# Attention weighing with the turned probabilities as stationary operand, and a new order of the programs

## The chip, the cores and the metric

The kernel runs on all eight NeuronCores of one Trainium2 chip. Each core computes one of the eight sequences of the batch; nothing is exchanged between cores. The time is that of the slowest core, in microseconds of device time, and the median of several runs is quoted. The engines of a core are TensorE (PE; PEld is its weight load), VectorE (DVE), ScalarE (ACT), GpSimd (POOL) and SyncE (SP), which issues transfers.

## The reference

A sequence has 512 tokens of 128 numbers. Three layers follow one another, all in fp32. The first and the last take a normed input, multiply it with the cosine and with the sine of a 128x128 matrix of angles, and add half the magnitude to the residual. The middle one is a transformer layer with 16 heads of 8 numbers, a rotary embedding, a causal window of 128 keys back, and a gated hidden layer of 352.

```python
x = x + 0.5 * spectral(layernorm(x))          # sqrt((x cos W)^2 + (x sin W)^2)
y = layernorm(x)
h = y + attention(layernorm(y) * g1 + b1)     # mask: j <= i and i - j <= 128
x = x + h + (silu(n @ w1) * (n @ w3)) @ w2    # n = layernorm(h) * g2 + b2
x = x + 0.5 * spectral(layernorm(x))
```

## The kernel before

The program is written engine by engine. Each engine has a list of steps, and the order in which they are called is written out by hand at the end of the engine's block. Steps on different engines are tied by semaphores alone, so an engine executes its list strictly in that order, and a step that waits holds up everything behind it.

The 512 tokens are four tiles of 128 (index t). Queries are cut into 16 blocks of 32, and the blocks into five groups g: (0-3), (4-6), (7-9), (10-12), (13-15). The 16 heads are four quads of four heads (index i). In group g and quad i the steps are:

- `mask(g, i)` writes the window's corners into PSUM bank i and `score(g)` adds the scores: for each block 128 rows (four heads by 32 queries) and 160 keys;
- `maximum(g, i)` on VectorE takes the negated row maxima. In 14 of the 20 cases `shift(g, i)` on TensorE adds them to the scores and `exp(g, i)` on ScalarE takes one exponential of 480 columns. In the six cases of `OFFSET` the maxima are the bias of three exponentials of 160 columns (`exp_blocks`), with no `shift`;
- `turn(g, i)` on VectorE transposes the probabilities in squares of 32 into `prob_T`, whose partitions are then four heads by 32 keys.

The values stand in `v_heads`, block diagonal: 36 columns per quad and block of 32 keys, 8 numbers and a column of ones for each of four heads. `weigh(u)` (u = 2g + a, two quads at a time) multiplies them as the stationary operand with up to four blocks of `prob_T` as the moving one. Its sums land in `OUT_BANK` as heads by queries. `o_copy(t)` on ScalarE collects a tile of them in SBUF and `weighedT(t)` on TensorE turns them back into queries by heads. Then, tile by tile: `normalise` (reciprocal and product, VectorE), `attn_T` (transposing matmul and a ScalarE copy), `project_out`, `residual`, `h_stats_`, `h_ln` and `h_exp`, `norm2`, `normed2T`, `hidden` and `hidden_gate`, `clamp_up`, three ScalarE steps for the sigmoid (`sigmoid_exp`, `sigmoid_ln`, `sigmoid_out`), `weight_up`, `gate`, `project_down`, `sum_x2`, and the last spectral layer (`turned_x2`, `spectral_2`, `square_2`, `power_2`, `mag2_ln`, `mag2_exp`, `x3_`). `values(k)` computes the values with small matmuls whose outputs go to four partition quarters in turn. `keep_warm(n, bank)` issues n matmuls of bf16 identities whose results nobody reads.

All ScalarE activations are recorded at line 344 of the kernel, in a helper; they are told apart by their tiles. One fp32 matmul of the code is two instructions in the profile.

## Time and profile before

| | us |
|---|---|
| median of 3 runs (66.79 to 66.85) | 66.82 |
| the profiled execution | 66.77 |
| its span, slowest of eight cores (64.7 to 65.0) | 65.0 |
| TensorE busy in the span | 56.8 |
| VectorE busy | 48.9 |
| ScalarE busy | 48.1 |
| GpSimd busy | 17.7 |

The span goes from the first to the last instruction of the core that took longest; the profiled execution's own time is 1.8 us longer. Busy times of engines overlap. All times in what follows are counted from the span's start.

### The profile page before, as it was taken

What the parts mean: (1) busy time and instruction counts of PE and PEld (TensorE: products, weight loads), DVE (VectorE), ACT (ScalarE), POOL (GpSimd) and SP (SyncE); (2) the same over time, 40 slices, a digit from 0 to 9 for tenths busy, and PEclk for the clock granted to TensorE, in tenths of its full rate; (3) what the DMA queues carried; (4) which work ended last, traced back from release to release, by engine and by line L of the source; (5) the groups of instructions that cost most, each with busy time, mean ns of one, the idle gap of its engine ahead of it and who ended that gap; (6) DMA issues with size and microseconds to landing.
All of it is one profiled execution on the core that took longest, in us unless ns stands there. A gap on an engine that the chain in (4) does not pass through costs nothing.

```text
span 65.0 us, 1883 instructions; the slowest of 8 cores (64.7 to 65.0 us)
## 1 busy us (share of the span) xinstructions
PE 56.8 (87%) x727; PEld 41.5 (64%) x727; DVE 48.9 (75%) x132; ACT 48.1 (74%) x148; POOL 17.7 (27%) x38
## 2 busy tenths in 40 slices
PE   0899999897999999999989999999988999998400
PEld 0325655455776677578858748899967898975100
DVE  1239075499899989959998995999947888897440
ACT  2514998888399999996924963499288699999940
POOL 5600052610580357204000004000087209134000
PEclk9999999999999999999999999999999999999965
DMA  0558992000000000000000000000000000000121
GB/s 0 179 144 102 410 364 76 0 0 0 5 15 0 0 0 10 0 0 10 0 0 0 10 0 0 0 0 10 0 0 0 0 0 0 0 10 0 40 69 52
DMA packets 1720, 2.45 MB, mean 38 GB/s; under 512 B 176, under 2 KB 1200, under 8 KB 1712
## 3 DMA queue, kind: packets, MB, share of 16 engines
q1 hardware_dynamic: 1568, 2.07, 10.8%
q10 hardware_dynamic: 144, 0.26, 1.2%
q8 instruction: 6, 0.10, 0.7%
q14 instruction: 2, 0.02, 0.1%
HBM read 2.07 MB, written 0.26 MB: 36 GB/s over the span
## 4 chain that ended last, share of the span: by engine, by line
PE 54%; ACT 29%; DVE 7%; issue 4%; POOL 1%; POOLq 0%; DVEq 0%; ACTq 0%
PE ps L1031 9%; PE ps L997 8%; PE ps L894 8%; ACT sig L344 6%; ACT prob L344 6%; PE ps L1008 5%; ACT mag L344 5%; PE ps L944 5%; PE ps L899 3%; PE ps L1049 3%; ACT ln_var L344 2%; ACT rstd L344 2%; ACT sq L344 2%; PE ps L957 2%; PE ps L1069 2%
## 5 line engine op out<-in xcount | busy, mean ns | idle before, releaser
L733 DVE STREAM_TRANSPOSE prob_T<-prob 128x480 f32<-128x480 f32 (+1 forms) x20 | 12.4, 659 | 0.1
L1031 PE MATMUL ps<-prob_T,v_heads 128*36 128x96 f32 (+3 forms) x256 | 9.9, 227 | 0.1
L894 PE MATMUL ps<-ident_b 128*128 128x512 bf16 x21 | 8.3, 484 | 1.9 <-POOL ident_b L252 1.9
L1031 PEld LDWEIGHTS ps<-prob_T,v_heads 128*36 128x36 f32 x256 | 8.9, 113 | 1.7 <-issue 1.3
L723 DVE TENSOR_REDUCE nmax<-ps 128x3 fp32r<-128x480 f32 (+1 forms) x14 | 8.8, 659 | 0.5 <-PE ps L997 0.5
L344 ACT ACTIVATE prob<-ps 128x480 f32<-128x480 f32 (+1 forms) x14 | 7.8, 584 | 1.6 <-PE ps L1008 1.5
L344 ACT ACTIVATE prob<-ps,nmax_offset 128x160 f32<-128x160 f32 x18 | 5.8, 399 | 2.5 <-DVE nmax_offset L723 2.5
L344 ACT ACTIVATE ln_var<-mv,const_col 128x1 f32<-128x1 f32 (+1 forms) x17 | 4.7, 289 | 2.3 <-DVE mv L648 2.2
L1008 PE MATMUL ps<-nmax,ident_r 128*128 128x480 f32 (+1 forms) x14 | 6.1, 459 | 0.0
L303 POOL TENSOR_SCALAR n<-h,mv,rstd 128x128 f32<-128x128 f32 x2 | 1.6, 792 | 16.6 <-ACT rstd L344 16.6
L997 PE MATMUL ps<-rope,q_heads 32*128 32x160 f32 (+4 forms) x128 | 5.6, 304 | 0.3 <-ACT q_heads L344 0.3
L997 PEld LDWEIGHTS ps<-rope,q_heads 32*128 32x128 f32 x128 | 4.4, 185 | 1.7 <-issue 0.9
L944 PE MATMUL ps<-n1T,qkv_sb 128*128 128x128 f32 (+1 forms) x24 | 4.5, 324 | 0.2 <-ACT n1T L344 0.2
L723 DVE TENSOR_REDUCE nmax_offset<-ps 128x3 f32<-128x480 f32 x6 | 3.9, 651 | 1.0 <-PE ps L997 1.0
L894 PEld LDWEIGHTS ps<-ident_b 128*128 128x128 bf16 x21 | 2.4, 117 | 3.4 <-POOL ident_b L252 1.9
L298 POOL TENSOR_SCALAR y<-x,mv,rstd 128x128 f32<-128x128 f32 x4 | 3.2, 793 | 3.6 <-ACT rstd L344 3.6
L344 ACT ACTIVATE q_heads<-rope,qkv_sb 128x128 f32<-128x128 f32 (+1 forms) x11 | 4.1, 452 | 0.0
L944 PEld LDWEIGHTS ps<-n1T,qkv_sb 128*128 128x128 f32 x24 | 3.3, 190 | 0.9 <-ACT n1T L344 0.7
L1069 PE MATMUL ps<-n2T,late_sb 128*128 128x128 f32 x24 | 3.6, 288 | 0.0
L976 PE MATMUL ps<-corner,ident_b 128*128 128x192 bf16 x16 | 3.2, 253 | 0.4 <-ACT prob L344 0.3
L1086 PE MATMUL ps<-late_sb,gated 128*128 128x128 f32 x24 | 3.5, 284 | 0.0
L344 ACT ACTIVATE v_heads<-ps,qkv_sb 128x256 f32<-128x256 f32 x8 | 3.5, 515 | 0.0
(102 smaller groups left out, 120.4 us busy)
## 6 DMA issues: line engine op xcount, KB each, us to landing
late_sb<-late SPq DMA_DIRECT2D x1, 640.0 KB, 5.9
cos_sin<-tables SPq DMA_DIRECT2D x1, 512.0 KB, 4.1
qkv_sb<-qkv SPq DMA_DIRECT2D x1, 358.0 KB, 4.2
raw<-angles ACTq DMA_DIRECT2D x1, 256.0 KB, 3.4
out<-x SPq DMA_DIRECT2D x4, 64.0 KB, 1.6
xt<-x SPq DMA_DIRECT2D x2, 64.0 KB, 3.2
xt<-x SPq DMA_DIRECT2D x1, 128.0 KB, 3.2
```

Source lines behind the costliest of these rows:

```text
L298: g.tensor_scalar(y[:, t], x1[:, t], mv[:, 1, t, 0:1], rstd[:, 1, t:t + 1], ALU.subtract, ALU.mult).then_inc(y_ready, 1)
L344: return nc.scalar.activation(*a, **k)
L723: v.tensor_reduce((nmax_offset if (g, i) in OFFSET else nmax)[:, g, i, 0:n], SCORE_BANK[i][:, 0:n * cs].rearrange("p (j c) -> p j c", c=cs ...
L733: v.transpose(dst, src).then_inc(turned, 1)
L894: mm(bank.rearrange("p (b n) -> p b n", b=4), ident_b[:, :], ident_b[:].unsqueeze(1).to_broadcast([P, 4, P]), start=True, stop=True)
L944: ins = mm(PROJ_BANK[k][i][:, at + m * n:at + (m + 1) * n], weights, n1T[:, cols(k)], start=True, stop=True)
L976: mm(corners(bank, n), ident_b[:, :], corner[:].unsqueeze(1).to_broadcast([P, n, 2, BQ]), start=True, stop=True, skip_group_check=True)
L997: ins = mm(SCORE_BANK[i][:, (m + 1) * cs - keys:(m + 1) * cs], q_heads[part, j].rearrange("p c n -> p (c n)"), rope[part, 1, low:low + key ...
L1008: mm(SCORE_BANK[i][:, 0:n * cs].rearrange("p (j c) -> p j c", c=cs), ident_r[:, :], nmax[:, g, i, 0:n].unsqueeze(2).to_broadcast([P, n, cs ...
L1031: ins = mm(dst, v_heads[:, j, 2 * a + b, :], turned_blocks(2 * a + b, col, high - low), start=(j == first), stop=True, skip_group_check=True)
L1069: ins = mm(CHAIN_BANK[t][:, c * P:(c + 1) * P], w1[:, c * P:(c + 1) * P], n2T[:, tile_cols(t)], start=True, stop=True)
L1086: ins = mm(CHAIN_BANK[t][:, 0:P], gated[:, t, c * P:(c + 1) * P], w2[:, c * P:(c + 1) * P], start=(c == 0), stop=(c == CHUNKS - 1))
```

## The change

The probabilities become the stationary operand and the values the moving one. For a tile, a quad, a block j of queries and a block of keys, one matmul has 32 stationary columns (queries) and 36 moving ones (values and ones), and writes the 32 partitions of block j. The sums of a tile land as queries by heads, in the layout that `normalise` reads. `weigh` now goes by tile and quad, `weighedT`, `o_copy`, `o_sb` and their semaphores go, and the tiles' chain of banks is another. There are 280 of these matmuls (40 for tile 0, 80 for each other tile) where there were 128, and 8 for `weighedT`. The six cases of `OFFSET` stay as they were.

```diff
-        CHAIN_BANK = (Y, TURN_BANK, S0, S2)
+        CHAIN_BANK = (OUT_BANK, TURN_BANK, Y, S0)
...
             def normalise(t):
-                dve.wait_ge(oT_mm, t + 1)
+                dve.wait_ge(weighed, QUADS * (t + 1))
...
-            def weigh(u):
-
-                g, a = divmod(u, 2)
...
-                for j in range(first, blocks[-1] + 1):
-                    low, high = max(j, blocks[0]), min(j + 4, blocks[-1]) + 1
-                    col = low * WIN + (j - low + 4) * BQ
-                    to = 2 * P * a + BQ * (SLOT[g] + low - blocks[0])
-                    for b in range(2):
-                        dst = OUT_BANK[2 * BQ * b:2 * BQ * b + VC, to:to + BQ * (high - low)]
-                        ins = mm(dst, v_heads[:, j, 2 * a + b, :], turned_blocks(2 * a + b, col, high - low), start=(j == first),
-                                 stop=True, skip_group_check=True)
-                ins.then_inc(pv_done, 1)
+            def weigh(t, i):
+
+                pe.wait_ge(turned, QUADS * LAST_GROUP[t] + i + 1)
...
+                blocks = range(TJ * t, TJ * (t + 1))
+                for r in range(TJ + 1):
+                    for j in blocks:
+                        key = j - TJ + r
+                        if key >= 0:
+                            part = slice(BQ * (j % TJ), BQ * (j % TJ + 1))
+                            at = j * WIN + r * BQ
+                            ins = mm(CHAIN_BANK[t][part, VC * i:VC * (i + 1)], prob_T[:, i, at:at + BQ], v_heads[:, key, i, :],
+                                     start=(key == max(j - TJ, 0)), stop=(r == TJ), skip_group_check=True)
+                ins.then_inc(weighed, 1)
```

`LAST_GROUP` is (0, 2, 3, 4): tile t is weighed when the last group with queries of it has been turned. All five engines' lists are ordered anew. The parts of the tiles' chains now stand among the attention groups earlier, and there are 29 filler matmuls in place of 21 (three instead of five stand ahead of the first scores, nine stand in the stage of group 2, three near the end).

On VectorE, the stretch of groups 3 and 4 before, from the normalisation of tile 1 on (`rden`, `attn`), up to the residual of tile 2:

```order
L738 RECIPROCAL rden<-ps 128x16
L741 TENSOR_TENSOR attn<-ps,rden 128x128
L723 TENSOR_REDUCE nmax_offset<-ps 128x3
L723 TENSOR_REDUCE nmax<-ps 128x3
L723 TENSOR_REDUCE nmax_offset<-ps 128x3
L723 TENSOR_REDUCE nmax<-ps 128x3
L733 STREAM_TRANSPOSE prob_T<-prob 128x480 x2
L760 TENSOR_SCALAR up<-ps 128x384
L733 STREAM_TRANSPOSE prob_T<-prob 128x480 x2
L747 TENSOR_TENSOR h<-ps,y 128x128
L644 BN_STATS st<-h 128x6
L648 BN_AGGR mv<-st 128x2
```

And VectorE now, in group 4, from its first maximum to the statistics of tile 2 behind the last transposition:

```order
L703 TENSOR_REDUCE nmax_offset<-ps 128x3
L703 TENSOR_REDUCE nmax<-ps 128x3
L703 TENSOR_REDUCE nmax_offset<-ps 128x3
L718 RECIPROCAL rden<-ps 128x16
L721 TENSOR_TENSOR attn<-ps,rden 128x128
L713 STREAM_TRANSPOSE prob_T<-prob 128x480
L745 TENSOR_TENSOR weighted<-ps,up 128x384
L703 TENSOR_REDUCE nmax<-ps 128x3
L727 TENSOR_TENSOR h<-ps,y 128x128
L713 STREAM_TRANSPOSE prob_T<-prob 128x480 x3
L624 BN_STATS st<-h 128x6
L628 BN_AGGR mv<-st 128x2
```

Before, the residual and statistics of tile 1 came behind the last transposition; now those of tile 1, and the normalisation, the weighting and the residual that belong to tiles 2 and 0, stand ahead of it.

On ScalarE, groups 3 and 4 before, from the first exponentials of group 3 (`prob`):

```order
L344 ACTIVATE prob<-ps,nmax_offset 128x160 x3
L344 ACTIVATE prob<-ps 128x480
L344 ACTIVATE prob<-ps,nmax_offset 128x160 x3
L344 ACTIVATE prob<-ps 128x480
L344 ACTIVATE o_sb<-ps 128x2x96
L344 ACTIVATE o_sb<-ps 128x2x32
L344 ACTIVATE ln_var<-mv,const_col 128x1
L344 ACTIVATE rstd<-ln_var 128x1
L344 ACTIVATE attnT<-ps 128x128
L344 ACTIVATE prob<-ps,nmax_offset 128x160 x3
L344 ACTIVATE n2T<-ps,qkv_sb 128x128
L344 ACTIVATE prob<-ps 128x480
```

The same place on ScalarE now, from group 3's first exponentials to those of group 4:

```order
L335 ACTIVATE prob<-ps,nmax_offset 128x160 x3
L335 ACTIVATE n2T<-ps,qkv_sb 128x128
L335 ACTIVATE attnT<-ps 128x128
L335 ACTIVATE prob<-ps 128x480
L335 ACTIVATE prob<-ps,nmax_offset 128x160 x3
L335 ACTIVATE prob<-ps 128x480
L335 ACTIVATE sig<-up 128x384
L335 ACTIVATE sig<-sig,const_col 128x384
L335 ACTIVATE ln_var<-mv,const_col 128x1
L335 ACTIVATE rstd<-ln_var 128x1
L335 ACTIVATE prob<-ps,nmax_offset 128x160 x3
L335 ACTIVATE sig<-sig 128x384
```

The copies of `o_sb` are gone; `normed2T(0)` and `attn_T(1)` stand between exponentials of group 3, and the sigmoid of tile 0 is among those of group 4.

## Rows read from the trace of the kernel before

**Rows 1.** The page: TensorE's granted clock in 40 slices, tenths of full.

```profile
PEclk9999999999999999999999999999999999999965
```

**Rows 2.** VectorE by stretch: start and end, length, busy (instructions), granted clock, DMA.

```profile
16.60:46.10 29.50, 27.37 (x52) 1.00 0.01 3
```

**Rows 3.** ScalarE after the last exponential, same columns.

```profile
45.30:62.60 17.30, 14.87 (x49) 0.99 0.02 5
```

**Rows 4.** The chain that ended last, attention stage: start, us, what.

```profile
33.28 1.03 PE ps L997 x24
...
38.62 1.03 PE ps L997 x24
```

**Rows 5.** VectorE in order of time: start, us, what, idle before it and releaser.

```profile
34.33 0.66 DVE L723 TENSOR_REDUCE nmax_offset<-ps 128x3 f32<-128x480 f32 x1 [0.30 <-PE ps L997]
34.90 0.65 DVE L723 TENSOR_REDUCE nmax<-ps 128x3 fp32r<-128x480 f32 x1
...
38.51 0.25 DVE L644 BATCH_NORM_STATS2 st<-h 128x6 f32<-128x128 f32 x1
38.79 0.18 DVE L648 BATCH_NORM_AGGREGATE mv<-st 128x2 f32<-128x6 f32 x1
...
40.28 0.26 DVE L738 RECIPROCAL rden<-ps 128x16 f32<-128x16 f32 x1 [0.74 <-PE ps L1049]
...
44.80 1.24 DVE L733 STREAM_TRANSPOSE prob_T<-prob 128x480 f32<-128x480 f32 x2
```

**Rows 6.** The chain that ended last, the tail.

```profile
47.47 0.45 ACT o_sb L344 x2
...
47.96 0.68 PE ps L1049 x4
...
48.66 0.27 DVE rden L738
...
48.96 0.30 DVE attn L741
...
49.30 0.33 PE ps L899
...
51.58 0.46 ACT n2T L344
...
62.61 0.35 DVE x L678
```

**Rows 7.** `values` (L957): a stretch with matmul and load busy; one matmul's duration.

```profile
24.60:25.50 0.90, 0.76 (x64) 0.65 (x64) 1.00 0.09 18
```

```profile
L957 PE MATMUL ps<-qkv_sb,n1T x128: 196/196/217, 17.9 to 25.2; 128*32 128x32 f32 x128
```

**Rows 8.** The removed `weigh` (L1031), one stretch, same columns.

```profile
28.80:30.00 1.20, 1.05 (x28) 0.97 (x28) 1.00 0.00 0
```

**Rows 9.** All of the removed `weigh` (L1031), the page's group.

```profile
L1031 PE MATMUL ps<-prob_T,v_heads 128*36 128x96 f32 (+3 forms) x256 | 9.9, 227 | 0.1
```

**Rows 10.** Instructions on `o_sb`: TensorE busy, its loads, ScalarE busy.

```profile
sum 46.40, PE 2.66 PEld 2.09 ACT 1.74; mean PE 1.33 PEld 1.04 ACT 0.87
```

**Rows 11.** VectorE by form: count, busy us and mean ns, idle before.

```profile
L765 DVE TENSOR_TENSOR weighted<-ps,up 128x384 f32<-128x384 f32 x4 | 2.2, 544 | 0.0
...
L747 DVE TENSOR_TENSOR h<-ps,y 128x128 f32<-128x128 f32 x4 | 1.1, 268 | 0.0
```

**Rows 12.** ScalarE by form after 45.3, same columns.

```profile
L344 ACT ACTIVATE sig<-sig,const_col 128x384 f32<-128x384 f32 x4 | 2.4, 608 | 0.0
L344 ACT ACTIVATE sig<-up 128x384 f32<-128x384 f32 x4 | 2.1, 535 | 0.4 <-DVE up L760 0.4
...
L344 ACT ACTIVATE ln_var<-mv,const_col 128x1 f32<-128x1 f32 x7 | 2.0, 290 | 1.2 <-DVE mv L648 1.2
...
L344 ACT ACTIVATE attnT<-ps 128x128 f32<-128x128 f32 x2 | 0.6, 278 | 0.0
```

**Rows 13.** ScalarE in order of time.

```profile
12.69 0.51 ACT L344 ACTIVATE mag<-mag,const_col 128x256 f32<-128x256 f32 x1 [0.29 <-POOL mag L276]
...
36.15 0.57 ACT L344 ACTIVATE prob<-ps 128x480 f32<-128x480 f32 x1 [0.16 <-PE ps L1008]
```

More of the change, by code:

```diff
@@ L43 @@
 NG = len(GROUPS)
-SLOT = (0, 4, 0, 4, 0)
-PIECES = (((0, 4, 0),), ((4, 3, 0), (0, 1, 3)), ((1, 2, 0), (4, 2, 2)), ((6, 1, 0), (0, 3, 1)))
-COMPLETE = (2, 6, 8, 10)
+LAST_GROUP = tuple(max(g for g, blocks in enumerate(GROUPS) if blocks[0] < TJ * (t + 1)) for t in range(TILES))
 POOL_NORMS, POOL_GATES, POOL_POWERS = 2, 2, 2
@@ L549, in _ @@
             spread_values(0, 3)
+            y_exp(2)
             split_heads(2, 0)
@@ L552, in _ @@
             split_heads(2, 2)
-            y_exp(0)
-            y_exp(1)
             exp(1, 0)
-            split_heads(2, 3)
             exp(1, 1)
@@ L559, in _ @@
             exp(1, 3)
+            split_heads(2, 3)
             spread_values(1, 0)
-            spread_values(1, 1)
-            spread_values(1, 2)
-            o_copy(0)
-            spread_values(1, 3)
-            y_exp(2)
+            attn_T(0)
             exp_blocks(2, 0)
@@ L569, in _ @@
             exp(2, 3)
-            attn_T(0)
+            spread_values(1, 1)
+            spread_values(1, 2)
+            h_ln(0)
+            h_exp(0)
+            spread_values(1, 3)
             exp_blocks(3, 0)
+            normed2T(0)
+            attn_T(1)
             exp(3, 1)
@@ L574, in _ @@
             exp(3, 3)
-            o_copy(1)
-            h_ln(0)
-            h_exp(0)
-            attn_T(1)
+            sigmoid_exp(0)
+            sigmoid_ln(0)
+            h_ln(1)
+            h_exp(1)
             exp_blocks(4, 0)
-            normed2T(0)
+            sigmoid_out(0)
+            normed2T(1)
+            attn_T(2)
             exp(4, 1)
-            o_copy(2)
             exp_blocks(4, 2)
             exp(4, 3)
-            sigmoid_exp(0)
-            h_ln(1)
-            h_exp(1)
-            o_copy(3)
-            sigmoid_ln(0)
-            attn_T(2)
-            normed2T(1)
-            sigmoid_out(0)
-            attn_T(3)
             h_ln(2)
@@ L596, in _ @@
             sigmoid_exp(1)
+            sigmoid_ln(1)
+            attn_T(3)
             normed2T(2)
+            turned_x2(0)
+            sigmoid_out(1)
             h_ln(3)
             h_exp(3)
-            sigmoid_ln(1)
-            sigmoid_out(1)
+            x2_ln(0)
+            square_2(0)
+            sigmoid_exp(2)
             normed2T(3)
-            sigmoid_exp(2)
-            turned_x2(0)
             sigmoid_ln(2)
             sigmoid_out(2)
+            mag2_ln(0)
+            x2_exp(0)
+            turned_x2(1)
             sigmoid_exp(3)
@@ L807, in _ @@
             maximum(0, 1)
+            maximum(0, 2)
             rotate_both()
-            maximum(0, 2)
             maximum(0, 3)
@@ L824, in _ @@
             turn(1, 3)
+            normalise(0)
             maximum(2, 0)
@@ L828, in _ @@
             maximum(2, 3)
-            normalise(0)
+            residual(0)
             turn(2, 0)
+            h_stats_(0)
             turn(2, 1)
@@ L835, in _ @@
             maximum(3, 1)
+            normalise(1)
             maximum(3, 2)
+            turn(3, 0)
             maximum(3, 3)
-            turn(3, 0)
+            clamp_up(0)
+            residual(1)
             turn(3, 1)
-            residual(0)
+            h_stats_(1)
             turn(3, 2)
-            h_stats_(0)
             turn(3, 3)
-            normalise(1)
             maximum(4, 0)
@@ L882, in _ @@
             power_2(2)
+            x3_(1)
             power_2(3)
-            x3_(1)
             x3_(2)
@@ L1151, in _ @@
             score(2)
-            weigh(2)
-            weighedT(0)
+            keep_warm(1, X)
+            attn_T(0)
+            keep_warm(3, X)
             shift(2, 1)
-            weigh(3)
+            project_out(0)
+            mask(3, 0)
+            keep_warm(1, X)
+            mask(3, 1)
             shift(2, 3)
-            attn_T(0)
-            mask(3, 0)
-            mask(3, 1)
+            keep_warm(1, X)
+            weigh(1, 0)
             mask(3, 2)
```

222 lines of the change are left out of this document (98 added, 124 removed).

## The prediction

> **What bounds the kernel now.** First the span by engine and stage. TensorE's granted clock is full (2.4 GHz) in every slice from the first to near the end [rows 1]; a slower clock is no cost here. Over the attention stage, from the first row maximum (16.6) to the end of the last transposition of probabilities (46.04), VectorE is busy 27.37 of 29.50 us [rows 2]. So in that stage 2.13 us of VectorE time is all that better timing could recover. After the last exponential ScalarE takes over: 14.87 busy of 17.30 us [rows 3].
>
> Next the chain that ended last. In the attention stage it goes round once per group: the scores of one group begin at 33.28 and of the next at 38.62, 5.34 us apart [rows 4]; one group's maxima, exponentials and transpositions pass in that time. VectorE's own list shows how nearly it is bound too: it waits 0.30 for a group's scores at 34.33, and 0.74 at 40.28 for the transposed sums of tile 1 [rows 5]. ScalarE and VectorE share this stage; what is put on VectorE there lengthens it once the waits are used.
>
> The tail in the chain: the last transposition of probabilities ends at 46.04 [rows 5]. Then come the last `weigh`, `o_copy(3)` (0.45), `weighedT(3)` (0.68), `normalise(3)` (48.66 to 49.26). From 51.58 the chain is ScalarE's queue without a break, until the last `x3_` on VectorE, which begins at 62.61 and takes 0.35 [rows 6]. It ends at 62.96. The tail is thus 46.04 to 62.96, 16.9 us: 3.2 to the end of `normalise(3)` at 49.26, and 13.7 from there.
>
> The profiled execution took 66.77 us, of which 65.0 is the span; the median of the runs is 66.82. I sum against 66.77.
>
> **The price of the new matmuls.** A `weigh(t, i)` for tiles 1 to 3 has 20 matmuls, 40 instructions in fp32, each with 32 stationary columns of probabilities and 36 moving columns, and successive ones write four different partition quarters. The trace has nearly this form: `values`, 128*32 by 128x32, also going round four quarters. Its 64 weight loads take 0.65 us, 10.2 ns each [rows 7]. Scaled by 36/32 that is 11.4 ns, and 40 take **0.46 us**. The other bound is the form that is removed: 28 instructions, stationary values, in 0.97 us of loads, 35 ns each [rows 8], which would make 1.4 us of the 40. The new form is nearest to `values` in shape and in quarters, so I take 0.46. Tile 0 has half as many per quad. All 560 instructions then cost about 14 x 0.46 = 6.4 us of TensorE instead of the 9.9 of the removed ones [rows 9]. `weighedT` and `o_copy` go as well, 2.7 us of TensorE and 1.7 of ScalarE [rows 10].
>
> The row shows a new small matmul instruction every 10 ns. The Trainium skill (TensorE: Matmul & The Clock Gate, Wait — 56ns, not 53.3ns?) says that start to start never drops below about 25 ns however few columns move. By it 40 instructions would take 1.0 us instead of 0.46, 14 us of TensorE in all instead of 6.4. The 64 rows here run below that floor, which speaks against it where quarters alternate.
>
> **Change part by part.**
>
> *Head of the tail.* Before, two `weigh` of 28 with a copy and a transposing matmul between the last probabilities and `normalise(3)`: 3.2 us. After, only `weigh(3, 3)` waits for the last transposition (one quad each): 0.05 handover + 0.46 + about 0.2 until the result is out + 0.25 behind the statistics and clamp that stand before `normalise(3)` on VectorE + 0.6 for `normalise(3)` = 1.6 [rows 6, 7]. **-1.6.** The 0.2 is the 196 ns that one matmul of `values` takes [rows 7]; the 0.25 is an estimate: statistics and clamp, some 0.43 + 0.55 of VectorE, run beside 0.72 of weighing.
>
> *Work moved ahead of the last transposition, on VectorE.* `residual(1)`, `h_stats_(1)`, `normalise(2)`, `weight_up(0)` and `residual(2)` now stand before it; 0.27 + 0.43 + 0.55 + 0.54 + 0.27 = 2.06 us [rows 5, 11]. `normalise(0)`, `residual(0)` and `h_stats_(0)` are merely earlier. Against this stand the 2.13 us of waits [rows 2]. The wait of 0.74 for `weighedT(1)` goes (there is none), as does that of 0.30, since the scores of a group are ready before VectorE is done. A new wait of about 0.25 comes: `normalise(1)` is third behind the scores of group 3 and needs three quads, 3 x 0.46 + 0.2 = 1.6 us after these scores, while the two maxima ahead of it take 1.2. I credit 1.15 of the 2.13. **+0.9.** Bounds: nothing recovered, +2.06; all recovered, -0.07.
>
> *ScalarE queue in the tail.* From `normalise(3)` to the end 13.7 us. Work of ScalarE that stood in this stretch and is ahead of it now: `sigmoid_exp(1)` and `sigmoid_ln(1)`, 0.54 + 0.61, and the pair for tile 2's norm, 0.29 for the logarithm and an estimated 0.2 for the short exponential behind it [rows 12]: 1.6 us. I credit 0.6 of it, because tile 3's own chain (norm, two hidden matmuls, three activations, down, turn, square, power, two more) is mostly latency and will stand where the queue stood, and `attn_T(3)` is now behind the two sigmoid steps. **-0.6.** Bounds: nothing, if latency rules; -1.6, if all of it counts.
>
> *ScalarE in groups 3 and 4.* `normed2T(0)` and `attn_T(1)` now stand before `exp(3, 1)`. Before, that ran at 36.15 [rows 13]. `normalise(1)` will end about 36.4; transposition 0.33 [rows 6] and copy 0.28 [rows 12] put `exp(3, 1)` at 37.1, 0.95 later. Behind it are `exp(3, 3)`, the masks and `score(4)`, which end about 40.5 instead of 39.65. VectorE, from 34.3 on, has four maxima at 0.57 from start to start, four transpositions at 0.6, a normalisation 0.55, a clamp of about 0.54, a residual 0.27, statistics 0.43 and the wait of 0.25 [rows 5, 11]: 6.7 us, until 41.0. So 0.5 of cover remains and the delay costs nothing. In group 4 `sigmoid_out(0)`, `normed2T(1)`, `attn_T(2)` stand before `exp(4, 1)`; VectorE has `turn(4, 0)`, `weight_up(0)`, `maximum(4, 3)`, `residual(2)` meanwhile (0.6 + 0.54 + 0.57 + 0.27, 2 us). Zero as well.
>
> *Front.* `y_ln(0)` and `y_exp(0)` move ahead of the first `split_heads`; the first falls in a wait of 0.29 [rows 13], the other costs up to 0.2 of ScalarE, of which I take nothing, since `mag` of unit 2 is waited for there too; bound +0.2. The rest of the new order up to 28.9 only fills waits: VectorE's sum up to the end of `turn(1, 3)` is unchanged.
>
> *Filler matmuls.* 29 instead of 21. Nine stand in the stage of group 2. Three ahead of `shift(2, 1)` take 0.65 us and end about when the maximum for it is done, so they hide; without that cover, +0.65.
>
> *DMAs.* None added or removed; outputs follow `x3_` as before.
>
> **Sum:** 66.77 + 0.9 - 1.6 - 0.6 = 65.5. I add 0.1 for handovers that hand work misses: **65.6 us**.
>
> **The rivals.**
>
> *The tail shortens fully.* All 1.6 of ScalarE's relief counts, and the middle recovers more waits: 63.9 to 64.9 us. For it: ScalarE is the unbroken chain for 11 us. Against: the per-tile chain has some two dozen handovers.
>
> *Nothing changes.* The work moved ahead costs 1.6 of its 2.06 us and the queue gives nothing: 66.77 + 1.6 - 1.6, 66.6 to 66.9. For it: new waits could replace the 0.30 and 0.74. Against: both came from work that is gone or has moved.
>
> *ScalarE blocks its exponentials (slower).* The place: `exp(3, 1)` behind `attn_T(1)`, and `exp(4, 1)` behind `attn_T(2)`. The price: each 1 us late beyond the cover. It decides when `exp(3, 1)` starts more than 0.5 us later than 37.1: VectorE then idles before group 4, and again in it. Two such stalls of 0.8 each: 65.6 + 1.6 = 67.2, range 66.9 to 67.6. For it: the cover is thin. Against: three of the waits that caused it are gone.
>
> *The weighing is slower than `values`.* Midway between the two rows, 11.4 and 35, an instruction takes 23 ns and a quad 0.92, 0.46 more. Three quads before `normalise(1)` give +1.4, `normalise(2)` past its slack some +0.5, the last quad +0.46: 65.6 + 2.3 = 67.9 us; at the full 35 ns over 70. For it: successive passes accumulate on the same sums, which `values` does not do. Against: everything else of the form is that of `values`. The floor of about 25 ns that the Trainium skill states (TensorE: Matmul & The Clock Gate, Wait — 56ns, not 53.3ns?) would lead to this case.
>
> **How the numbers follow.** Forecast (65.0 to 66.4) 0.55; full tail 0.15; nothing 0.07; blocked exponentials 0.13; slow weighing 0.10. The range 64.2 to 67.2 holds the forecast, most of the full tail, nothing, and half of the blocked case, about 0.82. A measurement tells 0.2% (0.13 us) from no change. Faster: 0.55 + 0.15 = 0.70; within 0.2%: 0.07; slower: 0.13 + 0.10 = 0.23.
>
> **What the profile after will show.** The loads of one `weigh` of tile 1 to 3 in 0.43 to 0.55 us. The last transposition ending near 46.9. VectorE with under 1.2 us idle in its attention stage. `exp(3, 1)` near 37.1. `normalise(3)` done 1.6 us after the last transposition; the last `x3_` near 61.9. I am wrong if a quad takes over 0.8 us, if VectorE waits over 0.5 us for the scores of group 4, or if the granted clock falls below full in the tail, where fewer matmuls are left.

## The result and the profile after

| | before | after |
|---|---|---|
| median, us | 66.81 (4 runs, 66.73 to 66.85) | 66.12 (4 runs, 65.87 to 66.22) |
| ratio to before, 95% interval | | 0.9887 [0.9858, 0.9916] |
| profiled execution, us | 66.77 | 66.22 |
| its span, slowest core | 65.0 | 64.4 |

The change gained 0.7 us; 65.6 was predicted, a gain of 1.2. Some executions of some kernels below are slow ones, with a lower granted clock on one die, and every ratio here is of the fast executions alone. The page of the kernel after first: TensorE's granted clock by slice, the new `weigh` (L1010) as matmuls and as weight loads, and the queue that brings instructions to the engines.

```profile
PEclk9999999999999999999999999999999999999998
q8 instruction: 8, 0.13, 0.8%
L1010 PE MATMUL ps<-v_heads,prob_T 128*32 128x36 f32 x560 | 7.4, 202 | 1.0 <-issue 1.0
L1010 PEld LDWEIGHTS ps<-v_heads,prob_T 128*32 128x32 f32 x560 | 6.3, 110 | 3.0 <-issue 1.9
```

The clock is full, as it was [rows 1]. The 560 instructions take 6.3 to 7.4 us where the removed form took 9.9 [rows 9]. "issue" is idle time for which the profile shows no releaser; it comes up again below. Now the attention stage, one row per group, cut at the first row maximum of each group, the last row at the end of the last transposition; the columns are start and end, length, busy us and instructions of TensorE, its weight loads, VectorE, ScalarE and GpSimd, granted clock, DMA.

```profile
16.80:24.00 7.20, 7.04 (x124) 5.12 (x126) 6.87 (x11) 5.91 (x19) 3.81 (x6) 1.00 0.02 5
24.00:30.00 6.00, 5.96 (x181) 4.09 (x182) 5.24 (x10) 4.25 (x10) 2.28 (x3) 1.00 0.02 5
30.00:35.30 5.30, 4.88 (x89) 2.89 (x92) 5.17 (x11) 4.61 (x14) 0.81 (x2) 1.00 0.00 0
35.30:41.50 6.20, 5.69 (x232) 4.54 (x233) 6.10 (x14) 4.93 (x14) 1.21 (x2) 1.00 0.02 5
41.50:47.87 6.37, 5.27 (x193) 4.51 (x183) 5.86 (x14) 3.90 (x11) 1.79 (x2) 1.00 0.02 5
16.80:47.87 31.07, 28.85 (x776) 21.15 (x778) 29.23 (x59) 23.59 (x66) 9.90 (x13) 1.00 0.02 4
```

The same cuts of the kernel before:

```profile
16.60:23.50 6.90, 6.88 (x117) 5.00 (x114) 6.68 (x12) 5.74 (x17) 3.15 (x5) 1.00 0.02 5
23.50:28.90 5.40, 5.26 (x132) 3.88 (x132) 4.73 (x8) 5.27 (x15) 2.18 (x3) 1.00 0.01 3
28.90:34.30 5.40, 5.13 (x94) 4.08 (x93) 5.08 (x10) 3.38 (x11) 0.79 (x1) 1.00 0.02 3
34.30:40.80 6.50, 6.45 (x115) 4.83 (x115) 5.66 (x14) 3.75 (x12) 0.79 (x1) 1.00 0.01 3
40.80:46.05 5.25, 5.25 (x91) 4.76 (x87) 5.18 (x11) 4.12 (x13) 0.00 (x0) 1.00 0.01 3
```

The reader is to see three things. Groups 0 and 1, which I had priced at nothing, are longer by 0.3 and 0.6; from exact starts of the maxima it is 0.92 together. (VectorE's busy time in them rises by 0.7, 0.5 of which is `normalise(0)`, which stood in group 2 and now runs in the wait for that group's scores.) Groups 2 and 3 are shorter by 0.1 and 0.3. Group 4 is longer by 1.1. TensorE, busy in all of it before, idles 1.1 us there; VectorE, busy 5.18 of 5.25 before, is busy 5.86 of 6.37.

**Where the time of group 1 went.** TensorE in order of time in the kernel after, from the shifts of group 1 to the scores of group 2 (L977; L874 are fillers, L956 masks, L988 shifts):

```profile
25.69 0.71 PE L1010 MATMUL ps<-v_heads,prob_T 128*32 128x36 f32 x40
...
26.37 0.45 PE L988 MATMUL ps<-nmax,ident_r 128*128 128x480 f32 x1
...
27.12 0.47 PE L988 MATMUL ps<-nmax,ident_r 128*128 128x480 f32 x1
...
28.08 0.59 PE L874 MATMUL ps<-ident_b 128*128 128x512 bf16 x2
...
28.90 1.10 PE L977 MATMUL ps<-rope,q_heads 32*128 32x160 f32 x24
```

The same place in the kernel before:

```profile
25.70 0.68 PE L1008 MATMUL ps<-nmax,ident_r 128*128 128x480 f32 x2
26.30 0.76 PE L1031 MATMUL ps<-prob_T,v_heads 128*36 128x128 f32 x16
...
27.81 1.10 PE L997 MATMUL ps<-rope,q_heads 32*128 32x160 f32 x24
```

Before, the last two shifts of group 1 ran back to back from 25.70, and the weighing came behind them. After, `weigh` of tile 0 stands between the shifts, so the last begins at 27.12, its exponential ends at 28.2, and masks and three fillers follow before the scores at 28.90, 1.09 later than before.

**Where the time of group 4 went.** Weight loads of `weigh` in three stretches: tile 1's three quads, tile 2's, and tile 3's.

```profile
35.22 1.18 PEld L1010 LDWEIGHTS ps<-v_heads,prob_T 128*32 128x32 f32 x120 [0.17 <-DVE prob_T L713]
41.23 0.72 PEld L1010 LDWEIGHTS ps<-v_heads,prob_T 128*32 128x32 f32 x72 [0.17 <-DVE prob_T L713]
43.03 0.55 PEld L1010 LDWEIGHTS ps<-v_heads,prob_T 128*32 128x32 f32 x48 [1.08 <-issue]
47.72 1.18 PEld L1010 LDWEIGHTS ps<-v_heads,prob_T 128*32 128x32 f32 x120
```

The first and the last take 9.8 ns an instruction. The middle one stops for 1.08 us in the midst of a step that has no wait inside it; I call this the pause. All eight cores show this pause, of 0.8 to 1.2 us in the loads and 0.7 to 1.1 in the matmuls, and at the same instruction: the matmul rows from the start of the span to it are 722.

```profile
0.00:42.00 42.00, 36.62 (x722) 24.14 (x723) 32.79 (x86) 31.12 (x90) 13.18 (x31) 1.00 0.18 52
```

VectorE in order of time shows what the pause holds up: `normalise(2)` at 43.73 waits 0.47, the only wait of VectorE over 0.1 us in group 4. So the 1.1 by which the group grew are this wait and 0.7 more of VectorE's busy time. The rows further down are the head of the tail.

```profile
43.73 0.26 DVE L718 RECIPROCAL rden<-ps 128x16 f32<-128x16 f32 x1 [0.47 <-PE ps L1010]
...
47.23 0.64 DVE L713 STREAM_TRANSPOSE prob_T<-prob 128x480 f32<-128x480 f32 x1
...
49.06 0.26 DVE L718 RECIPROCAL rden<-ps 128x16 f32<-128x16 f32 x1 [0.36 <-PE ps L1010]
49.35 0.29 DVE L721 TENSOR_TENSOR attn<-ps,rden 128x128 f32<-128x128 f32 x1
```

**The tail.** The last transposition ends at 47.87 and `normalise(3)` at 49.64: 1.77 us where it was 3.2 [rows 6]. From there the last `x3_` ends at 62.37: 12.73 where it was 13.7. The chain that ended last:

```profile
46.93 0.86 PE ps L1050 x6
47.80 1.22 PE ps L1010 x103
...
62.02 0.35 DVE x L658
```

And TensorE over that piece:

```profile
46.90:54.60 7.70, 7.70 (x168) 6.91 (x167) 5.98 (x19) 5.73 (x18) 2.69 (x5) 1.00 0.01 4
```

Before, this chain was ScalarE's queue from 51.58 on [rows 6]. Now TensorE has no gap from 46.9 to 54.6, on every core, and the chain runs through it without a break up to 54.58, while ScalarE is busy 5.73 of 7.70 us. The bound of the first half of the tail has moved.

### The profile page after: what moved, and what is told of

It is laid out like the page before. It is cut to its first block, busy times and chain, and to the rows that moved or that the text cites. A ratio compares the mean times of both kernels' runs of the same rounds, so it can differ in the third digit from the quotient of the medians.

```text
span 64.4 us, 2463 instructions; the slowest of 8 cores (63.8 to 64.4 us)
## 1 busy us (share of the span) xinstructions
PE 53.3 (83%) x1023; PEld 37.5 (58%) x1023; DVE 48.8 (76%) x132; ACT 47.4 (74%) x141; POOL 17.6 (27%) x38
## 4 chain that ended last, share of the span: by engine, by line
PE 48%; DVE 19%; ACT 17%; issue 6%; DMA 5%; DVEq 0%
PE ps L1010 9%; PE ps L977 8%; DMA raw<-angles 5%; PE ps L988 5%; PE ps L1050 5%; PE ps L924 5%; DVE nmax L703 5%; ACT mag L335 4%; DVE nmax_offset L703 3%; PE ps L1031 3%; DVE prob_T L713 3%; PE ps L1044 2%; PE ps L937 2%; ACT sq L335 2%; PE ps L956 2%
## 5 line engine op out<-in xcount | busy, mean ns | idle before, releaser
L874 PE MATMUL ps<-ident_b 128*128 128x512 bf16 x29 | 10.7, 446 | 1.9 <-POOL ident_b L243 1.9
L1010 PE MATMUL ps<-v_heads,prob_T 128*32 128x36 f32 x560 | 7.4, 202 | 1.0 <-issue 1.0
L1010 PEld LDWEIGHTS ps<-v_heads,prob_T 128*32 128x32 f32 x560 | 6.3, 110 | 3.0 <-issue 1.9
L988 PE MATMUL ps<-nmax,ident_r 128*128 128x480 f32 (+1 forms) x14 | 6.5, 464 | 0.7 <-DVE nmax L703 0.5
L977 PE MATMUL ps<-rope,q_heads 32*128 32x160 f32 (+4 forms) x128 | 5.6, 304 | 0.5 <-ACT q_heads L335 0.5
L874 PEld LDWEIGHTS ps<-ident_b 128*128 128x128 bf16 x29 | 3.1, 112 | 4.2 <-POOL ident_b L243 1.9
L977 PEld LDWEIGHTS ps<-rope,q_heads 32*128 32x128 f32 x128 | 4.4, 185 | 1.6 <-DVE rope L692 0.6
L924 PE MATMUL ps<-n1T,qkv_sb 128*128 128x128 f32 (+1 forms) x24 | 4.6, 324 | 0.3 <-ACT n1T L335 0.3
L924 PEld LDWEIGHTS ps<-n1T,qkv_sb 128*128 128x128 f32 x24 | 3.5, 190 | 1.4 <-ACT n1T L335 1.0
L304 POOL TENSOR_TENSOR gated<-weighted,sig 128x384 f32<-128x384 f32 x2 | 2.0, 996 | 8.2 <-ACT sig L335 5.1
L988 PEld LDWEIGHTS ps<-nmax,ident_r 128*128 128x128 f32 x14 | 2.7, 193 | 2.2 <-DVE nmax L703 1.6
L1050 PEld LDWEIGHTS ps<-late_sb,gated 128*128 128x128 f32 x24 | 3.0, 193 | 1.1 <-DVE gated L750 1.0
L956 PE MATMUL ps<-corner,ident_b 128*128 128x192 bf16 x16 | 3.3, 251 | 0.4 <-ACT prob L335 0.2
```

The source lines that it names most:

```text
L304: g.tensor_tensor(gated[:, t], weighted[:, t], sig[:, t], ALU.mult).then_inc(gated_pool, 1)
L874: mm(bank.rearrange("p (b n) -> p b n", b=4), ident_b[:, :], ident_b[:].unsqueeze(1).to_broadcast([P, 4, P]), start=True, stop=True)
L924: ins = mm(PROJ_BANK[k][i][:, at + m * n:at + (m + 1) * n], weights, n1T[:, cols(k)], start=True, stop=True)
L956: mm(corners(bank, n), ident_b[:, :], corner[:].unsqueeze(1).to_broadcast([P, n, 2, BQ]), start=True, stop=True, skip_group_check=True)
L977: ins = mm(SCORE_BANK[i][:, (m + 1) * cs - keys:(m + 1) * cs], q_heads[part, j].rearrange("p c n -> p (c n)"), rope[part, 1, low:low + key ...
L988: mm(SCORE_BANK[i][:, 0:n * cs].rearrange("p (j c) -> p j c", c=cs), ident_r[:, :], nmax[:, g, i, 0:n].unsqueeze(2).to_broadcast([P, n, cs ...
```

## The experiments

Theory 1 had been formed from these rows: the new weighing and the tail gain about 2.4 us, the order ahead of group 2 loses 0.9 of it, and group 4 loses more, through the pause or through VectorE's added work. The rivals were that the form of weighing itself brings the difference in the groups, and that VectorE's sum does. Gaps below are between the first maxima of successive groups, and "tail" is from the end of the last transposition to that of the last `x3_`. In the tail, cores of one run agree within about 0.03 us where the clock is held.

**The weighing alone.** Before's order on all engines; `weigh(u)`, `o_copy` and `weighedT` are replaced.

```diff
-            weigh(6)
+            weigh(2, 0)
+            weigh(2, 1)
...
-            weigh(7)
+            weigh(2, 2)
+            weigh(2, 3)
...
-            weighedT(3)
```

> The new weighing alone, in the orders of before: every engine's list is that of the kernel before, with o_copy and weighedT taken out and each old weigh of two quads replaced by the quads that can be weighed there. Theory 1 (the gain of the change is in the tail's head and in the tiles' chains standing earlier; the new weighing by itself only shortens the head of the tail): about 1.3 us off the kernel before, 65.4 to 65.8, with max(2, 0) still near 28.9 and the last transposition at or before 46.0. Rival (the new form itself loses in the middle, by its bursts or by the larger program): last transposition later than 46.3, time 66.3 or more. If TensorE's program refill makes the pause seen in the changed kernel, a pause of 0.5 to 1 us stands here too, after the same 722 matmuls, in the weighing of quads 2 and 3 of tile 2.

Measured: 68.91 us, 1.0278 [1.0244, 1.0312]. Theory 1's time was missed. The rival's numbers came (a last transposition at 45.5 to 48.4 over the cores, a time over 66.3), but most of the loss has a cause that neither had named: the clock. The slowest core in the stretch of group 2:

```profile
28.80:35.20 6.40, 4.31 (x36) 2.48 (x33) 5.07 (x10) 3.01 (x9) 0.67 (x1) 0.76 0.00 0
```

The granted clock is between its two levels: part of the stretch ran at 1.2 GHz. The stretch is 1.0 longer than before's. TensorE's matmuls are longer at that clock, so its 4.31 busy of 6.40 us belong to the fall. On the two cores that kept the full clock there, TensorE was busy 3.1 of 5.2 us, where before has 5.13 of 5.40.

One core (1) kept 1.000 throughout. There, first maximum to end took 45.87 us where before takes 46.33, and the tail 16.69 against 16.92. The rest of that gain is small because two large terms cancel: group 3 is 0.87 shorter (5.59), and group 4 is 0.85 longer (6.11), with a pause of 0.87 in the matmuls in it. The rival's "larger program" is thus right about group 4.

**The same with ten fillers**, to hold the clock.

```diff
+            keep_warm(4, X)
...
+            keep_warm(4, X)
...
+            keep_warm(2, X)
```

> The new weighing in the orders of before as in the first run of it, with ten filler matmuls in the gaps that the old weighing of group 1 and the transposing matmul left. Theory 1 (that run lost its time to the lower clock alone; core 1, whose clock held, was 0.46 us faster than before from first maximum to end): granted clock 0.98 or more on all cores, ratio 0.990 to 0.996. Rival (the larger program or the new form costs by itself): clock held but ratio over 1.0.

Measured: 66.92 us over the five fast of twelve executions (67.71 over all twelve), 1.0023 [0.9990, 1.0056]. In the profiled execution the six cores that held the clock took 45.72 to 46.28 from first maximum to end, none over before's 46.33, with a tail of 16.69 to 16.71. The other two lost their clock in the tail, which then took 18.04. Core 3, the slowest, and below it core 1, which kept the clock:

```profile
46.00:50.00 4.00, 2.51 (x32) 1.97 (x20) 2.37 (x10) 2.70 (x9) 2.82 (x4) 0.88 0.02 4
50.00:54.00 4.00, 4.00 (x26) 3.90 (x26) 2.55 (x9) 2.49 (x7) 0.16 (x1) 0.69 0.02 4
```

```profile
46.00:50.00 4.00, 2.51 (x58) 1.97 (x53) 2.70 (x12) 2.66 (x9) 2.55 (x4) 1.00 0.01 4
```

The clock fell within a stretch in which TensorE was busy 2.51 of 4.00 us, but on core 1 the same 2.51 of 4.00 went with a full clock, so the busy time alone does not say which core loses it. The 2.7 us of TensorE work on `o_sb` that went [rows 10] had filled some of TensorE's time; that their going is what let the clock fall is likely and not shown. Neither theory's condition was met: the clock was not held on all cores.

On one core (5) the pause was absent. Its time from first maximum to last transposition is 28.75 us, 0.67 under before's 29.42; on the others pauses of up to 0.72 us took part or all of that back. So the new form has a gain of its own, and the pause and the clock hide it in the time of the kernel.

**Fillers of group 2 out of the kernel after.**

```diff
-            keep_warm(2, X)
...
-            keep_warm(3, X)
...
-            keep_warm(1, X)
```

Ten matmuls in seven calls.

> The changed kernel without the ten filler matmuls between weigh(0, 3) and weigh(1, 1). Theory 1 (they cover nothing: the clock stays at its upper level and each costs 0.21 us where scores wait behind it): the granted clock stays at 0.98 or more, score(2) starts 0.4 us earlier, time 0.2 to 0.6 us lower, 65.5 to 65.9. Rival (they hold the clock): granted clock under 0.95 in groups 2 and 3, time over 66.5. Pause in TensorE's stream: if it is tied to the count of instructions (program refill), it stays after the 722nd matmul, so ten matmuls later in the weighing of tile 2 (81 of 120 done instead of 71); if it is tied to a wait or a bank it stays at 71.

Measured: 67.24 us, 1.0037 [1.0006, 1.0069]. Three cores held the clock in group 2 and took 0.4 us less from first maximum to the first maximum of group 4; five did not, as the rival had said. The slowest core in group 2, where the kernel after needs 5.3:

```profile
29.80:36.40 6.60, 5.52 (x78) 3.71 (x81) 5.26 (x11) 4.76 (x14) 1.71 (x3) 0.60 0.01 2
```

The fillers cost about 0.4 us by their time in TensorE's queue and save more than they cost. Theory 1's gain was missed; the rival's time, over 66.5, came. The run also moved the pause. With ten instructions fewer ahead of it, it came ten later in the step, in the loads and by the count of rows up to it:

```profile
42.97 0.83 PEld L1010 LDWEIGHTS ps<-v_heads,prob_T 128*32 128x32 f32 x82 [0.17 <-DVE prob_T L713]
44.42 0.44 PEld L1010 LDWEIGHTS ps<-v_heads,prob_T 128*32 128x32 f32 x38 [0.61 <-issue]
```

```profile
0.00:44.10 44.10, 37.97 (x722) 25.53 (x723) 33.14 (x87) 31.54 (x91) 13.54 (x31) 0.92 0.19 49
```

In the kernel with the weighing alone the 722nd instruction lies in the last two quads of tile 2, and the pause stood there (0.98 in the loads, after 45 of 80), on a core with a full clock:

```profile
0.00:41.20 41.20, 35.14 (x722) 22.93 (x723) 32.66 (x85) 29.84 (x89) 11.66 (x28) 1.00 0.18 53
```

The pause belongs to a count of instructions, not to a place of the program. In all kernels with the new weighing, wherever the largest pause of a core is 0.4 us or more, it stands after 722 matmul rows.

It has smaller companions. Where a step of `weigh` runs over row 340 or row 850, a short pause stands there too. In the kernel with before's order up to group 2 (below) one of 0.1 to 0.5 us comes after 79 of the 80 loads of tile 0 (row 340 of the matmuls), and where it is 0.4 or more the gap from group 1 to group 2 is 5.6 us or more in place of 5.38:

```profile
27.18 0.11 PEld L1010 LDWEIGHTS ps<-v_heads,prob_T 128*32 128x32 f32 x1 [0.41 <-issue]
```

In the kernel with the weighing alone, three cores show one of 0.33 to 0.61 us after row 850.

**Parts of before's order ahead of group 2.** `shift(1, 2)`, `shift(1, 3)` ahead of `weigh(0, *)`, and pieces of the first stage put back.

```diff
+            shift(1, 2)
+            mask(2, 0)
+            shift(1, 3)
             weigh(0, 0)
             weigh(0, 1)
-            mask(2, 0)
-            shift(1, 2)
             weigh(0, 2)
-            shift(1, 3)
...
+            rotate_both()
             maximum(0, 2)
-            rotate_both()
```

> The changed kernel with two early pieces of its order put back: rotate_both and normedT(2) ahead of the third maximum, shift and exponential of group 0, and in group 1 the four shifts ahead of the weighing of tile 0 and split_heads(2, 3) after the first exponential. Theory 1 (1.1 of the 1.8 us by which the last transposition is late were lost before the first maximum of group 2, at 30.02 instead of 28.92): that maximum back at 28.9 to 29.2, the last transposition near 46.9, and the time 65.2 to 65.5. Rival (the loss is absorbed later by VectorE's waits, or comes back as a wait of another kind): first maximum earlier but the time within 0.3 us of the changed kernel's 66.1.

Measured: 66.70 us, 0.9972 [0.9954, 0.9991]: missed by both, and slower than the kernel after. VectorE and TensorE of this kernel in order of time:

```profile
19.14 0.69 DVE L687 TENSOR_TENSOR rot<-ps,cos_sin 128x512 f32<-128x512 f32 x1 [0.65 <-PE ps L924]
```

```profile
27.75 1.23 PE L1010 MATMUL ps<-v_heads,prob_T 128*32 128x36 f32 x80
```

The rotation that I had moved ahead of a maximum waited 0.65 us for its projection, so the first gap grew from 7.21 to 7.75. And the weighing, now behind the shifts, stands as a block of 80 ahead of the scores of group 2, and the second gap is 6.08, as it was (6.01). An order in parts is not the sum of its parts.

**All of before's order ahead of group 2.** Every engine's list up to `score(2)` as before, from there as after; the new `weigh(0, *)` stands where `weigh(0)` and `weigh(1)` stood.

```diff
             project(1, 0)
+            project(1, 1)
+            shift(0, 0)
             values(0)
-            shift(0, 0)
-            project(1, 1)
...
             score(1)
-            values(2)
-            shift(1, 0)
-            keep_warm(1, OUT_BANK)
-            shift(1, 1)
             weigh(0, 0)
             weigh(0, 1)
+            shift(1, 0)
+            values(2)
+            shift(1, 1)
...
+            shift(1, 3)
             weigh(0, 2)
-            shift(1, 3)
...
-            keep_warm(2, X)
```

> Front and group 1 wholly in the order of before on all engines (the earlier try put back only pieces, and left project(1, 1) behind shift(0, 0), and all of the weighing of tile 0 between the last exponential of group 1 and score(2)); from score(2) on the order of the changed kernel. Theory 1 (0.34 us are lost from group 0 to 1 by the late project(1, 1), and 0.58 from group 1 to 2 by weighing and fillers that stand before score(2)): the first maximum of group 2 comes 12.3 us after that of group 0 instead of 13.2, the last transposition 0.7 to 0.9 us earlier, time 65.2 to 65.5, ratio 0.975 to 0.981. Rival (the pause for the program's refill comes at a fixed time, so what arrives earlier waits longer): the pause grows by what was gained, and the time stays within 0.3 us of the changed kernel.

Measured: **65.05 us** (64.99 to 65.45), 0.9741 [0.9715, 0.9767], 1.04 us under the kernel after run beside it (66.09), the fastest of all. Its slowest core by group, and the tail as the last row:

```profile
16.57:23.45 6.88, 6.86 (x116) 4.97 (x114) 6.68 (x12) 5.72 (x17) 3.15 (x5) 1.00 0.02 5
23.45:28.82 5.37, 5.26 (x178) 3.85 (x179) 5.14 (x10) 4.13 (x12) 2.97 (x4) 1.00 0.02 6
...
46.66:61.17 14.51, 11.95 (x188) 9.31 (x183) 10.67 (x35) 12.38 (x40) 3.15 (x6) 1.00 0.04 10
```

Groups 0 and 1 have before's lengths again; groups 2 to 4 and the tail are those of the kernel after (5.29, 6.20, 5.89 to 6.35, and 14.51). The order ahead of group 2 is thus a loss of its own of 0.9 to 1.0 us, independent of the rest. Theory 1 stands. Its rival is out: the pause did not grow by what was gained, being 0.50 to 0.96 us in the matmuls for 0.70 to 1.07 in the kernel after. All five engines' lists went back at once, so this run does not say which engine's list costs the time.

**VectorE's added work out of group 4.** `weight_up(0)` and `residual(2)` behind the last transposition; `project_down(0)` behind `weigh(3, 3)`. Otherwise the kernel after.

```diff
-            weight_up(0)
...
-            residual(2)
...
+            weight_up(0)
+            residual(2)
...
-            project_down(0)
...
             weigh(3, 3)
+            project_down(0)
```

> The changed kernel with residual(2) and weight_up(0) put behind the last transposition on VectorE (and project_down(0) behind weigh(3, 3) on TensorE, since it needs the gate). Theory 1 (VectorE is bound in group 4, so work moved out shortens it by its own length): the last transposition 0.6 to 0.8 us earlier against the first maximum of group 4, the tail longer by 0.5 to 1.2; time within 0.4 of the changed kernel, more likely slower. Rival (the stretch is bound by exponentials and the pause): the last transposition moves by less than 0.3 us.

Measured: 67.48 us, 1.0088 [1.0057, 1.0119]. VectorE in group 4 on the slowest core:

```profile
45.72 0.68 DVE L713 STREAM_TRANSPOSE prob_T<-prob 128x480 f32<-128x480 f32 x1 [0.30 <-ACT prob L335]
46.58 1.24 DVE L713 STREAM_TRANSPOSE prob_T<-prob 128x480 f32<-128x480 f32 x2 [0.17 <-ACT prob L335]
```

VectorE is busy 5.34 us in the group, 0.5 less than in the kernel after, and the group is hardly shorter: 5.86 to 6.33 over the cores, against 6.08 to 6.45, and on cores with a pause of the same length 0.02 to 0.03. The tail is 1.12 longer. The rival's number came, and the rows show why: two new waits for ScalarE's exponentials, 0.30 and 0.17 us, stand where the work was taken out. So VectorE's sum is not the only bound of group 4; the exponentials are another, as near. That VectorE's added work costs nothing there is not shown, and the next run speaks against it.

**One exponential ahead in group 3.** `exp(3, 1)` ahead of `normed2T(0)` and `attn_T(1)` on ScalarE, which is the case that the prediction held against itself as the slower side.

```diff
+            exp(3, 1)
             normed2T(0)
             attn_T(1)
-            exp(3, 1)
```

> The changed kernel with normed2T(0) and attn_T(1) put behind exp(3, 1) on ScalarE. Rival of the prediction (ScalarE blocks its exponentials): exp(3, 1) starts near 37.0 instead of 37.76, score(4) and the last transposition come 0.4 to 0.7 us earlier and the time falls to 65.5 to 65.8. Theory 1 (VectorE's own work covers it; max(4, 0) waits for nothing at 41.51): no change of the last transposition by more than 0.2 us, and the time within 0.2 us of the changed kernel.

Measured: 66.70 us, 0.9969 [0.9955, 0.9983], 0.6 slower than the kernel after, which neither theory had. VectorE and the weight loads:

```profile
39.63 0.56 DVE L740 TENSOR_SCALAR up<-ps 128x384 f32<-128x384 f32 x1 [0.88 <-PE ps L1031]
```

```profile
41.90 1.38 PEld L1010 LDWEIGHTS ps<-v_heads,prob_T 128*32 128x32 f32 x120 [0.17 <-issue]
```

The hidden matmuls of tile 0 are late, and the clamp behind them in VectorE's list waits 0.88, so group 3 is 7.17 long. The order in the change was the better one, and `exp(3, 1)` behind the two copies cost nothing there. The run also shows group 4 without a pause: `weigh` of tile 2 begins 0.7 us later than in the kernel after and runs through; on one core 0.3 of a pause is left in the matmuls. Group 4 takes 5.73 on all cores, 0.35 to 0.72 less than in the kernel after, which is the most that the pause can cost there; 0.5 of the growth over before's 5.26 is there without it. The whole group on the slowest core, same columns as above:

```profile
42.41:48.13 5.72, 5.26 (x157) 4.25 (x148) 5.69 (x14) 3.89 (x11) 1.59 (x2) 1.00 0.02 6
```

VectorE is busy 5.69 of 5.72 us, without a wait over 0.1 us. With the pause gone, VectorE's sum is what this group takes, and the 0.5 are the work that was moved into it (5.69 for 5.19 before).

**An exponential earlier in group 4**, on top of before's order up to group 2: `exp(4, 1)` on ScalarE, `shift(4, 1)` ahead of `weigh(2, 3)`, `maximum(4, 3)` ahead of `normalise(2)`.

```diff
+            shift(4, 1)
             weigh(2, 3)
...
+            maximum(4, 3)
             normalise(2)
```

> That version with group 4 opened up: exp(4, 1) straight behind the first exponential on ScalarE, its shift(4, 1) ahead of weigh(2, 3) on TensorE, maximum(4, 3) ahead of normalise(2) on VectorE. Theory 1 (group 4 is held by VectorE's sum, 5.9 us from its first maximum to the last transposition, plus what the pause adds): from first maximum of group 4 to last transposition 5.9 to 6.1 instead of 6.15 to 6.35, time 0 to 0.2 us lower. Rival (the exponentials behind normed2T(1) and attn_T(2) hold it): the stretch falls below 5.7 and the time by 0.4 or more.

Measured: 65.53 us, 0.9795 [0.9772, 0.9817]: missed, and slower than the repeat of the kernel without the edit in the same session (65.20, 0.9751 [0.9731, 0.9772]). Weight loads in order of time:

```profile
40.27 0.73 PEld L1010 LDWEIGHTS ps<-v_heads,prob_T 128*32 128x32 f32 x73 [0.17 <-DVE prob_T L713]
42.15 0.15 PEld L1010 LDWEIGHTS ps<-v_heads,prob_T 128*32 128x32 f32 x7 [1.14 <-issue]
```

```profile
45.44 0.29 DVE L727 TENSOR_TENSOR h<-ps,y 128x128 f32<-128x128 f32 x1 [0.47 <-PE ps L1022]
```

The pause comes ahead of the shift too, so `shift(4, 1)` does not get past it, and `normalise(2)` waits 0.49, as the cores without the edit do (up to 0.74). The maximum that now stands ahead of it leaves a hole further on: `residual(2)` waits 0.47 for its projection. At the same length of pause group 4 is 0.47 longer and the tail 0.28 shorter.

**No fillers in the tail**, on top of before's order up to group 2.

```diff
-            keep_warm(1, S2)
...
-            keep_warm(1, S2)
...
-            keep_warm(1, S2)
```

> That version without the three filler matmuls among the last spectral steps. Theory 1 (they hold the clock, as those of group 2 do): the granted clock falls before the last spectral matmuls and the tail grows from 14.5 to 14.7 us or more. Rival (too near the end to matter): tail 14.3 to 14.5 us, time the same or 0.1 us lower.

Measured: 65.42 us, 0.9771 [0.9743, 0.9799], with a tail of 14.46 to 14.48 for 14.51, and a clock that is full to the end of the last `x3_` on every core. The rival is right: the three fillers neither cost nor save. The medians differ by 0.22 from the repeat (65.20), and the intervals overlap.

**Repeats.** The kernel after, and the one with before's order up to group 2, once more.

> The changed kernel once more, as the base for the runs beside it on this chip. Expected as measured first: ratio to the kernel before 0.989, a pause of TensorE after the 71st instruction of the last three quads of tile 2, first maximum of group 2 some 13.2 us after the first maximum of group 0.

> The version with the old order up to score(2), once more as the base for the two beside it. Ratio to the kernel before 0.974, 65.0 to 65.2 us.

Measured: 66.09 us, 0.9892 [0.9865, 0.9920], and 65.20 us, 0.9751 [0.9731, 0.9772]. Both hold.

## Why the prediction was off, step by step

The sum, on the core shown; measured terms add up to 66.77 + 0.17 + 0.92 + 0.73 - 2.41 = 66.2 us, with 0.17 by which the first maximum starts later. (These starts scatter over the cores, 16.29 to 16.63 before and 16.39 to 16.80 after, so the 0.17 is less sure than the rest.)

| step | predicted | measured |
|---|---|---|
| a quad of the new form | 0.46 | 0.39 |
| front and order up to group 2 | 0 | +1.09 (0.17 start, 0.34, 0.58) |
| groups 2 to 4, first maximum to last transposition | +0.9 | +0.73 |
| head of the tail | -1.6 | -1.45 |
| rest of the tail | -0.6 | -0.97 |

**The step that failed** is "the rest of the new order up to 28.9 only fills waits: VectorE's sum up to the end of `turn(1, 3)` is unchanged". Its list of steps was the same, and the stretch still grew, by 0.92 us up to the first maximum of group 2. VectorE's sum has no say in when its group is ready. The run with before's order up to there took the whole term away. That TensorE's list is behind it is read from the rows: for group 1, the weighing of tile 0, masks and fillers now stand ahead of the last shifts and of `score(2)`; for group 0, a rotation waits 0.20 us at 22.03 for a projection (`L924`), where before it waited for none. No run put TensorE's list back alone. I had counted TensorE's work there by its amount and not by what stands behind it. Of the fillers I had weighed the three ahead of `shift(2, 1)`, while three others stand ahead of `score(2)`, on the path.

That 66.1 us lies inside the forecast of 65.0 to 66.4 is in part luck: the missed term of 0.9 to 1.1 was partly made up by the rest of the tail (0.37 better than its term) and by groups 2 to 4 (0.17 better).

**The price of the new matmuls** was right in kind and a little high. A quad takes 0.39 us (three in 1.18), 9.8 ns an instruction, close to the `values` that I scaled from [rows 7] and nowhere near the 35 ns of the form removed [rows 8]. The floor of about 25 ns from start to start that the Trainium skill states (TensorE: Matmul & The Clock Gate, Wait — 56ns, not 53.3ns?) does not hold for these rows: 120 loads in 1.18 us are 9.8 ns each. The rival of slow weighing is out.

**Work moved ahead on VectorE.** The size was near and the reason was right in the main. VectorE is busy 29.23 in its stage, 1.86 more than before [rows 2], where I had said 2.06. In groups 2 to 4 it is busy 1.2 more and waits 0.5 less, which gives the 0.73. The credit of 1.15 for waits recovered was too large: the waits that I had named come to 0.74 + 0.30 - 0.25 = 0.79, the other 0.36 had no row, and over the whole stage only 0.29 came back (2.13 became 1.84). In groups 2 and 3 the waits on the scores and on the transposed sums went, and these groups became 0.1 and 0.3 shorter. In group 4 a wait that I did not have came, 0.47 behind the pause, beside 0.7 more of busy time. Taking work out of group 4 did not shorten it, since the exponentials bound it as nearly. (The `order` list of VectorE before, shown ahead of the prediction, is of group 4 and ends with the residual and statistics of tile 1, not of tile 2.)

**`exp(3, 1)`** began at 37.76 where 37.1 was predicted. The first maximum of its group is 0.98 later than before (35.31 and 34.33), so measured from there it came 0.3 earlier than I had it. Counted from the span's start it is 0.66 late, past the 0.5 at which I had the rival decide, but that condition left out that the whole group could be late. ScalarE in order of time:

```profile
37.76 0.57 ACT L335 ACTIVATE prob<-ps 128x480 f32<-128x480 f32 x1
```

VectorE does not wait behind it, so the cover held. The rival of blocked exponentials is out for `exp(3, 1)`, by this and by the run that unblocked it and lost 0.6, and the run with `exp(4, 1)` earlier lost as well.

**Head of the tail.** Predicted 1.6, measured 1.77. I had one quad behind the last transposition. In fact `project_down(0)` stands ahead of `weigh(3, 1)`, and three quads follow it (47.73 to 49.0). `normalise(3)` waited 0.36 for them, not for the statistics and the clamp, for which I had 0.25. The two errors nearly cancel.

**Rest of the tail.** The gain was 0.97, between my 0.6 and the 1.6 of the full case, and the chain is no longer ScalarE's: with two sigmoid steps and a norm gone from ScalarE's queue, TensorE's list is what is full up to 54.6, 7.70 of 7.70 us. The rival "tail shortens fully" was right in that more than 0.6 counts, and wrong that the middle would recover more waits. The clock did not fall in the tail of this kernel, but it did on two cores in that of the form alone with fillers elsewhere.

I had also written that the profile would show VectorE under 1.2 us idle in the attention stage (it is 1.84), the last transposition near 46.9 (47.87) and the last `x3_` near 61.9 (62.02 to 62.37).

## What to carry to other kernels

When a change comes with a new order, price the order by what stands in each in-order list between a result and the next step that feeds the loop, not by the sum of one engine's work alone: an engine's unchanged sum says nothing where another engine's list decides when its input is there. Where the sum does bound a stretch, look for the bound behind it before work is moved out. Kernels that had matmuls taken away lost the clock on some cores, so read the granted clock of each stretch and core as well as the time saved. And when a gain and a loss come in one edit, put the old order back stage by stage: here a whole stage of it, in one piece, gave 1.0 us, while pieces of the stage gave a loss.

## What was unexpected of the hardware

**A pause in TensorE's stream at a fixed count of instructions.** Matmul instructions of 10 ns run into it: TensorE waits for nothing that the profile shows, on all eight cores of the kernel after, for 0.7 to 1.1 us in the matmuls, and for 0.0 to 1.3 us over all kernels with the new weighing. It stands after 722 matmul rows, ten later in the step with ten fillers fewer, in another tile's quads with another order, and it is absent or at most 0.3 us where the burst began 0.7 us later. Shorter ones stand after rows 340 and 850. The kernel before had 727 matmul rows in all and shows no such pause inside a step; the instruction queue moved 6 packets in it, and 8 in this one. The Trainium skill (Runtime: NRT & Kernel Launch, Instruction fetch mechanics) says that each engine's program comes in blocks of 256 instructions while the one before runs, and that the cost of crossing is "mostly hidden" because instructions are dispatched more slowly than they are brought. The spacing agrees with such blocks: a matmul and its load are two instructions, so the 128 matmul rows from 722 to 850 are 256 instructions, and the 382 from 340 to 722 are 764, near three times 256. If the pause is such a crossing, it is not hidden here. That the pause is tied to the count was shown; that it is the refill of the program was not isolated, and anything else that comes every 256 instructions, the recording of the trace included, would look the same.

**The granted clock of kernels with less work on TensorE.** In group 2 of the form alone, six cores fell to the lower level for a part, and two kept the full clock with TensorE busy 3.1 of 5.2 us. In the tail of the same form with fillers, two of eight cores fell to it, and core 1 kept it with the same 2.51 busy of 4.00 us that core 3 had. With 4.88 of 5.30 in group 2 the kernel after kept it on every core. On one chip and in one run some cores lost it and others didn't, with the same program; what sets them apart, no run shows.
